# One of GpSimd's two weight-residue quarters goes to VectorE in the expert stage of a transformer block

**Profiler page.** The page is one execution under the profiler, slowest core; times in us unless marked ns, Lnnn a source line. Parts: engine busy times, 40 slices in busy tenths (PEclk is TensorE's granted clock), DMA queues, the critical chain, the costliest instruction groups (busy, mean ns, idle before and its releaser), DMA issues.

```text
span 1004.6 us, 15992 instructions
## 1 busy us (share of the span) xinstructions
PE 909.0 (90%) x5950; PEld 828.4 (82%) x5950; DVE 579.3 (58%) x977; ACT 500.9 (50%) x879; POOL 272.8 (27%) x152
## 2 busy tenths in 40 slices
PE   0379999999999999999999999995499999999995
PEld 0368677788888888889999999994499999999995
DVE  2578433342223233323479888886388778788882
ACT  2352422232233223223455555541498888888882
POOL 1364030010001001001334555553313333333333
PEclk9996999999999999999999999997699999999998
DMA  7122977030004102001554555521788888888862
GB/s 217 65 75 87 253 238 201 1 105 0 0 1 144 55 0 62 23 0 46 163 165 137 182 169 170 178 69 43 233 246 232 228 235 237 235 235 241 230 181 32
DMA packets 56045, 135.96 MB, mean 135 GB/s; under 512 B 9491, under 2 KB 26515, under 8 KB 55988
## 3 DMA queue, kind: packets, MB, share of 16 engines
q1 hardware_dynamic: 42242, 105.69, 34.5%
q0 software_dynamic: 12800, 28.50, 11.9%
q10 hardware_dynamic: 946, 1.03, 0.4%
HBM read 105.40 MB, written 29.79 MB: 135 GB/s over the span
## 4 chain that ended last, share of the span: by engine, by line
PE 77%; DVE 13%; DMA 3%; ACT 2%; issue 2%; POOL 1%; SPq 1%; POOLq 0%; ACTq 0%; DVEq 0%
PE bank L1010 24%; PE bank L1012 23%; PE bank L1011 23%; DVE big L738 2%; DVE w_lo L547 2%; DVE h_lo L553 2%; DVE mix L738 2%; DMA cvec<-in_cond_v 2%; PE bank L1075 1%; PE bank L1329 1%; DVE w_lo L564 1%; DMA routed_x<-rows,small 1%; PE bank L1065 1%; ACT w_hi L348 1%; PE bank L1249 1%
## 5 line engine op out<-in xcount | busy, mean ns | idle before, releaser
L553 DVE SCALAR_TENSOR_TENSOR h_lo<-bank,h_hi 128x512 fp32r<-128x512 f32 x192 | 131.9, 689 | 253.9 <-ACT h_hi L353 253.6
L353 ACT ACTIVATE h_hi<-bank 128x512 fp32r<-128x512 f32 x192 | 114.3, 597 | 328.1 <-PE bank L1012 266.9
L1010 PE MATMUL bank<-act_hi,w_hi 128*128 (+2 forms) x528 | 181.2, 343 | 38.1 <-DVE w_lo L564 37.9
L939 POOL TENSOR_TENSOR w_lo<-raw,w_hi 128x1024 fp32r<-128x1024 f32 x42 | 104.5, 2498 | 406.9 <-ACT w_hi L348 406.8
L1010 PE MATMUL bank<-h_hi,w_hi 128*128 128x256 f32 (+1 forms) x528 | 184.9, 350 | 6.1 <-DVE h_lo L569 3.6
L348 ACT ACTIVATE w_hi<-raw 128x1024 fp32r<-128x1024 f32 x172 | 183.6, 1070 | 0.0
L547 DVE TENSOR_TENSOR w_lo<-raw,w_hi 128x1024 fp32r<-128x1024 f32 x130 | 159.9, 1231 | 37.1 <-ACT w_hi L348 35.6
L1012 PE MATMUL bank<-act_hi,w_lo 128*128 (+2 forms) x528 | 178.5, 338 | 0.0
L1011 PE MATMUL bank<-act_lo,w_hi 128*128 (+2 forms) x528 | 178.4, 338 | 0.0
L1011 PE MATMUL bank<-h_lo,w_hi 128*128 128x256 f32 (+1 forms) x528 | 177.7, 337 | 0.0
L1012 PE MATMUL bank<-h_hi,w_lo 128*128 128x256 f32 (+1 forms) x528 | 177.6, 336 | 0.0
(11 more groups left out here) (175 smaller groups left out, 1487.7 us busy)
## 6 DMA issues: line engine op xcount, KB each, us to landing
raw<-in_w_moe SPq DMA_DIRECT2D x92, 512.0 KB, 4.7
raw<-in_w_ex SPq DMA_DIRECT2D x64, 512.0 KB, 3.9
routed_x<-pad_rows POOLq DMA_DIRECT2D x2, 8385.0 KB, 39.9
raw<-in_w_sh SPq DMA_DIRECT2D x12, 512.0 KB, 4.5
big<-routed_x SPq DMA_DIRECT2D x22, 258.0 KB, 4.3
big<-in_moe_b SPq DMA_DIRECT2D x23, 128.0 KB, 4.7
big<-in_xT SPq DMA_DIRECT2D x4, 512.0 KB, 14.4
raw<-in_w_l SPq DMA_DIRECT2D x4, 512.0 KB, 15.5
```

The costliest lines, as they stand in the source:

```text
L353: act.activation(h_hi[:, u % RING, :], bank[u % RING][:, :], ACT.Relu).then_inc(hi, 1)
L553: dve.scalar_tensor_tensor(h_lo[:, u % RING, :], bank[u % RING][:, :], 0.0, h_hi[:, u % RING, :].bitcast(F32), ALU.max, ALU.subtract).then ...
L939: pool.tensor_tensor(w_lo[:, slot, c], raw[:, q, :], w_hi[:, slot, c].bitcast(F32), ALU.subtract)\
L1010: pe.matmul(out, a_hi, b_hi, start=start, stop=False, skip_group_check=True)
```

**Timings so far.**

| quantity | value |
|---|---|
| median of 3 runs | 1005.88 us (1005.18 to 1006.0) |
| profiled execution | 1006.27 us, span 1004.6 us |
| TensorE busy | 909.0 us, 90% of the span |
| VectorE busy | 579.3 us, 58% |
| ScalarE busy | 500.9 us, 50% |
| GpSimd busy | 272.8 us, 27% |
| mean granted TensorE clock | 0.963 of full speed |

**Computes.**

```python
out_a = einsum(relu(einsum(hidden, expert_wi[type])),     expert_wo[type])
out_b = einsum(relu(einsum(hidden, expert_wi[type + 1])), expert_wo[type + 1])
expert_out = out_a * wa + out_b * wb
g   = softmax(relu(gi @ gate_w1) @ gate_w2)        # gi: first token of expert_out, s0, s1, s2
out = expert_out * g[0] + s0 * g[1] + s1 * g[2] + s2 * g[3]
...
logits = out @ Wr.T ; top-2 of 8 experts           # the routing of the next part
```

**Change tried.** In the expert stage VectorE's split runs for three quarters (units 0, 1 and 2 of each set) and not for two; GpSimd splits quarter 3 alone for the weight sets made in that stage. The first expert set is split earlier and stays as it was, as do the sets of the other stages.

```diff
@@ VectorE, expert_step
                     if U == 1 and gates:
                         experts_sum(s - 1)
-                    if experts and u < 2 and not (last and k == 1):
+                    if experts and u < 3 and not (last and k == 1):
                         split_lo(W_EX + 2 * s + k + 1, 1 - k, u)
                     if U == 2 and routes:
                         take_logits(s - 2)
                         likeliest(s - 2, routes == 1)
@@ GpSimd
             def split_set(w, slot):
-                for q in (2, 3):
+                for q in (3,) if W_EX < w < W_MO else (2, 3):
                     split_lo(w, slot, q)
```

**Predicted.** The prediction took TensorE to bound the expert stage: 1005.9 us, plus 9.7 us of longer waits for take_logits, minus 1.2 us at gate_hidden, gave 1014.4 us. It predicted 1014 us, range 1007 to 1018.

**Effect.** Slower: a run takes 0.78% more time than it did.

The changed kernel takes 1013.48 us (median of four runs, 1012.24 to 1014.88), against 1005.7 us before (the median, now of four runs): a ratio of 1.0078, 95% interval 1.0065 to 1.0091, so it is slower by 0.78%. The profiled execution took 1013.93 us, its span is 1012.0 us and its mean granted TensorE clock 0.957, where it was 0.963.

The account below looks back on a forecast made before the run.

Parts of the forecast that it names:

- TensorE bounds the stage: Expert stage: TensorE busy 19.36 and 19.11 of 20 us in two windows, so only VectorE operations it waits for matter.
- the wait for take_logits would grow: Start of gate_experts, L1249: TensorE's six waits, 4.2 us in all, grow because the unit 2 subtract precedes take_logits; 9.7 us.
- 1.6 us more for each step: Wait at L1249: growth by the subtract's 1.22 us plus 0.4 us for ScalarE, at six steps, 9.7 us.
- The 0.4 us: VectorE ahead of the added subtract: its wait for ScalarE's w_hi, 10.3 / 26 = 0.4 us each.
- The relief: VectorE's mix operations: fewer GpSimd collisions return a few us per step, counted little as off the TensorE path.
- The last wait in the forecast: TensorE at L1256, for gate_hidden: the 1.2 us of waits may go, since a later TensorE gives VectorE time.
- The rival in the forecast: VectorE at unit 2: relief advances take_logits more than the subtract delays it; 5.4 us vanish, about 1000.5 us; faster 0.13.

**Why the prediction's time held and its sum did not.**

**The main cause.** The change makes the kernel 0.78% slower (1.0065 to 1.0091) because VectorE's new subtract at unit 2 (the third of the eight units of a step, which handles one batch) stands ahead of take_logits. TensorE waits for take_logits in six steps before it starts gate_experts, its products for the gate; the wait grew, and the clock fell after half of the longer waits. With that one subtract put behind take_logits, and all 15 still on VectorE, the kernel took 1000.83 us instead of 1013.48 us, 0.54% less than the kernel before.

**Which wait counts.** The prediction said that TensorE bounds the stage and that the wait for take_logits would grow. Both came true: it grew from 4.2 to 11.0 us, in six steps as before. Moving only the subtract of unit 2 gave 1017.96 us, moving only that of unit 6 gave 1003.67 us against 1006.27 us before. Both put about the same amount of work on VectorE (eight and seven subtracts), so it is the place that counts and not the load.

**How much the wait grows.** The prediction had 1.6 us more for each step: 1.22 us for the subtract and 0.4 us of waiting for ScalarE, 9.7 us in all. That was too much: the wait grew by (11.0 - 4.2) / 6 = 1.13 us for each. The 0.4 us was the mean over all subtracts of the stage; at unit 2 VectorE was idle only about 0.17 us ahead of the subtract, since h_lo, its operation before that (the residue of the hidden layer), had started late itself. In the step looked at, the subtract took 1.14 us up to the next start, so take_logits came 1.32 us later after h_lo. And h_lo started 0.21 us after ScalarE's h_hi had ended, where it had been 0.44 us, which gave 0.23 us back: 1.14 + 0.17 - 0.23 = 1.08 us, near the 1.10 us by which this step's wait grew, 0.76 to 1.86 us.

**The relief, the step that failed.** The prediction saw that GpSimd's subtracts stretch VectorE's operations, and counted little for their relief, as it lay "off the TensorE path". It does not. When the added subtract stands behind take_logits, what is left of the change is worth 5.4 us (ratio 0.9946), and moving the subtract of unit 6 alone gives 0.34%. With the change, the first two mix operations of a step (VectorE's weighted sums of the experts' outputs, at unit 6) fall from 1762 to 748 ns in the mean; with the subtract of unit 2 behind take_logits, TensorE's step falls from 27.53 to 26.74 us.

How it reaches TensorE stands in the waits of its weight loads (PEld), which come ahead of the products: the waiting line, what ended the wait, the us in all, the times and the longest. Before the change, from 440 to 710 us:

```profile
PEld bank L1256 <- DVE small L714: 2.7, 7, 0.8
PEld bank L1010 <- DVE h_lo L553: 1.9, 6, 0.6
```

After it, the wait for h_lo is gone, and of the other one only the last is left, at the end of the stage:

```profile
PEld bank L1256 <- DVE small L714: 0.7, 1, 0.7
```

So in six steps the weight loads waited for an h_lo that VectorE started late, behind the stretched mix operations, and for gate_hidden (L714), late behind the two comparisons of L763, which took 3.01 us in one step before the change and 0.26 us after it. Each half of the change takes away one of the two: with the subtract of unit 6 alone moved, the wait for h_lo is gone and 3.3 us at gate_hidden are left; with that of unit 2 alone, 1.9 us for h_lo are left and 1.0 us at gate_hidden. With both moved and the one of unit 2 behind take_logits, these two waits fall by 3.9 us and the one for take_logits falls from 4.2 to 3.0 us: 5.1 us together, nearly all of the 5.4 us.

VectorE's busy time in the whole span hardly moved, 579.3 to 578.6 us, although it had 15 x 1.23 = 18.4 us more subtracts: the stretching that vanished was about as long. The Trainium skill, page "SBUF — State Buffer", section "SBUF: two separate sides", has VectorE and GpSimd sharing a pair of ports as an exclusive lock, which a VectorE operation with two SBUF inputs also needs while GpSimd reads SBUF. The traces agree: after the change, the mix operation that still collides started at 601.31 us, just after GpSimd's subtract (601.14 to 603.55 us), and ended at 604.10 us, 2.79 us where 0.75 us is usual. An h_lo, one input of which is in PSUM, took its usual 0.69 us before the change although it started at 613.65 us, within a subtract of GpSimd that ran from 613.46 us on for 2.42 us. No run took GpSimd's subtracts away without giving them to VectorE, so that the collisions alone make the relief stays argued.

**The clock, missing from the sum.** After three of the six waits of 1.75 to 1.86 us the granted clock fell from 1.00 to 0.50, and each of those steps took 1.4 us more than the others (29.46 to 29.50 against 28.05 us). With the changed kernel's wait filled by products whose results are not used, the clock stayed up and the kernel took 1008.0 us. The dips therefore cost about 5.5 us between the medians, 3 x 1.4 = 4.3 us in the profiled execution. The prediction priced a wait by its length alone. The Trainium skill, page "TensorE: Matmul & The Clock Gate", section "Why this matters for your kernels", warns that idle gaps between bursts of products lower the throughput in the middle of a kernel. The trace agrees in kind, with gaps of 1.75 to 1.86 us in three cases of six; these are shorter than the gaps that the page's row warns of, and here the measurement decides. Behind each of these waits stand the eight one-column products of gate_experts (1.05 us), so TensorE did little for longer than the wait itself.

**What the sum was made of.** From the kernel before: -0.54% by what VectorE gains (the subtract behind take_logits, 0.9946), +0.78% by the place ahead of take_logits with the clock kept up by the unused products (1.0024 against 0.9946), +0.54% by the clock (1.0078 against 1.0024), together +0.78%. The last wait in the forecast, at gate_hidden, was to save 1.2 us because TensorE comes later; TensorE's products there waited 0.5 us less and its weight loads 2.0 us less, and as much less with the subtract behind take_logits, where TensorE is not later, so this too is the relief. The forecast of 1014 us came out near the 1013.48 us by luck: the relief that it left out and the clock that it did not know were of one size. The rival in the forecast, that VectorE enters unit 2 late and gains by the relief, was partly true, but at 0.23 us for each step it was no match for the 1.32 us.

**What to carry to other kernels.**

Before work is moved to an engine, look for the one operation there that the bounding engine waits for, and keep the new work behind it; with the same subtract ahead of that operation the kernel took 1013.48 us, and behind it 1000.83 us. Work moved from GpSimd to VectorE can shorten VectorE's other operations by about as much as it adds, as here, so read the spread of an operation's duration (0.75 or 2.78 us for the same shape) and not its busy time. A wait of TensorE is priced by its length and by what the clock does after it.

**What was unexpected of the hardware.**

A wait of TensorE of 1.75 to 1.86 us, in a stage where it is otherwise busy without a pause, was followed by a lower granted clock in three of six cases, and waits of up to 1.91 us again in three of six when only the subtract of unit 2 was moved; the waits ahead of gate_experts in the kernel before, up to 0.9 us, were not. What decides between the cases is not shown. It is not the length of the wait alone: near 490 us the clock fell in the kernel before too (0.79 from 488 to 492 us), after 24 products of eight columns that took 2.74 us and a wait of only 0.27 us; in one of the six traces it did not. And 84 products that serve nothing, put into those waits, made the kernel 5.5 us faster.
